# Splitting the last batch of an edge stage in two, and moving the joins of the last three batches from ScalarE to VectorE

**Trace summary.** How to read it: one execution, slowest core, us unless ns; L and a number is a source line. 1 busy time by engine, 2 the same in 40 slices (tenths; PEclk the granted TensorE clock), 3 DMA queues, 4 the chain that set the end, 5 groups by cost and what they waited for, 6 DMA issues and landing times. The chain is left out here.

```text
span 2792.5 us, 49119 instructions
## 1 busy us (share of the span) xinstructions
PE 1744.4 (62%) x11035; PEld 1537.9 (55%) x11035; DVE 2347.7 (84%) x5622; ACT 1284.0 (46%) x4592; POOL 1944.6 (70%) x2030
## 2 busy tenths in 40 slices
PE   1967646656666666666577646556656666666566
PEld 1855446555566555655455446555556665565444
DVE  7977668888898888888687678888888888888588
ACT  0037614444444444444577614444444444444555
POOL 2636677777777777777277677777777777777276
PEclk8579957777767677777699967887777677777655
DMA  5539886666666666665277776666666666665311
GB/s 135 89 142 356 320 230 184 185 184 184 185 184 184 185 182 185 186 186 166 70 275 277 277 212 185 184 185 185 185 185 184 184 185 185 183 184 164 121 47 37
DMA packets 386053, 512.90 MB, mean 184 GB/s; under 512 B 74933, under 2 KB 297835, under 8 KB 373268
## 3 DMA queue, kind: packets, MB, share of 16 engines
q0 software_dynamic: 101952, 328.62, 37.8%
q1 hardware_dynamic: 274712, 179.39, 22.0%
q10 hardware_dynamic: 9104, 1.86, 0.4%
HBM read 382.63 MB, written 142.96 MB: 188 GB/s over the span
## 5 line engine op out<-in xcount | busy, mean ns | idle before, releaser
L1248 POOL DMA_INDIRECT g_rows<-node_kv,edge_key_sb x1564 | 1481.9, 947 | 482.7 <-issue 466.4
L1428 ACT ACTIVATE acc<-g_ps_sum 128x127 f32 x1564 | 413.0, 264 | 680.3 <-DVE g_gained L1360 547.9
L1489 PE MATMUL g_ps_q<-g_qw,g_hot_t 128*128 128x128 f32 x3128 | 620.0, 359 | 53.9 <-DMA g_qw<-node_q 53.9
L1489 PEld LDWEIGHTS g_ps_q<-g_qw,g_hot_t 128*128 128x128 f32 x3128 | 577.7, 272 | 60.2 <-DMA g_qw<-node_q 55.1
L1432 ACT ACTIVATE acc<-acc,g_gained,g_scale x1564 | 600.0, 384 | 2.2 <-issue 1.2
L1478 PE MATMUL g_ps_sum<-g_hot,g_rows 128*128 128x128 f32 x3128 | 580.2, 353 | 0.0
L1478 PEld LDWEIGHTS g_ps_sum<-g_hot,g_rows 128*128 128x128 f32 x3128 | 557.0, 270 | 0.1
L1282 DVE TENSOR_TENSOR g_rows<-g_rows,g_ps_q 128x512 f32<-128x512 f32 (+1 forms) x446 | 263.8, 609 | 140.1 <-DMA g_rows<-node_kv,edge_key_sb 114.6
L1512 PE MATMUL g_ps_a<-g_ends,head_of_row 112*8 112x56 f32 x224 | 34.4, 246 | 506.0 <-DVE g_alpha L1317 506.0
L1512 PEld LDWEIGHTS g_ps_a<-g_ends,head_of_row 112*8 112x8 f32 x224 | 13.5, 87 | 524.1 <-issue 524.1
L1445 ACT ACTIVATE g_exp_t<-g_shifted 112x128 f32<-112x128 f32 x112 | 34.6, 309 | 426.8 <-DVE g_shifted L1301 426.8
(11 more groups left out here) (249 smaller groups left out, 2875.2 us busy)
## 6 DMA issues: line engine op xcount, KB each, us to landing
g_qw<-node_q SPq DMA_DIRECT2D x1564, 64.0 KB
g_rank_row<-edge_rank SPq DMA_DIRECT2D x110, 448.0 KB
g_rows<-node_kv,edge_key_sb POOLq DMA_INDIRECT x1564
node_agg<-n_agg SPq DMA_DIRECT2D x24, 256.0 KB, 2.3
node_rows<-node_x SPq DMA_DIRECT2D x2, 1792.0 KB
node_q<-l_blank_q SPq DMA_DIRECT2D x1, 3200.0 KB
node_q<-n_q_sb,node_slot POOLq DMA_INDIRECT x112
node_kv<-n_kv,node_id POOLq DMA_INDIRECT x112
```

Source lines behind the costliest of these rows:

```text
L1248: g_.indirect_dma_start(out=rows[b % U][:, g, :], out_offset=None, in_=scratch["kv"][:, :], in_offset=bass.IndirectOffsetOnAxis(ap=tab["ke ...
L1428: a.activation(acc[:, bass.ds(w + 1, P - 1)], ps_sum[q % BANKS][:, n, 1:P], ACT.Copy).then_inc(s["copied"], 1)
L1489: ins = t.matmul(ps_q[q % BANKS][:, n, :], hot_t[b % 2][:, g, :], qw[b % 2][:, g, :], start=True, stop=True)
```

**Timings so far.**

| | us |
|---|---|
| median of 3 runs | 2794.91 (2793.76 to 2797.79) |
| the profiled execution | 2794.18, span 2792.5 |
| DVE (VectorE) busy | 2347.7, 84% |
| POOL (GpSimd) busy | 1944.6, 70% |
| PE (TensorE) busy | 1744.4, 62% |
| ACT (ScalarE) busy | 1284.0, 46% |
| L1428, ACT's copy of the sums, 1564 times | 413.0, mean 264 ns |
| L1432, ACT's join, 1564 times | 600.0, mean 384 ns |

**Task.**

```python
k_j, q_i, v_j = (k[src], q[dst], v[src])
kw = rel_apply(k_j, etype, Watt)
a = (kw * q_i).sum(-1) * pri[:, etype].T / SQRT_D
amax = jax.ops.segment_max(a, dst, num_segments=n)
ex = jnp.exp(a - amax[dst])
den = jax.ops.segment_sum(ex, dst, num_segments=n)
alpha = ex / (den[dst] + 1e-16)
m = rel_apply(v_j, etype, Wmsg)
agg = jax.ops.segment_sum(alpha[..., None] * m, dst, num_segments=n)
out = jax.nn.silu(typed_linear(agg.reshape(n, HID), ntype, Wa))
```

**Modification.** The last 12 tiles of a layer become two batches, one of 8 and one of 4, so that an edge stage has 57 batches and its loop one step more. The seam flags (which edges of a tile begin a new target) lie in a table by batch of 14 tiles; those of the last batch lie on higher partitions there, and ScalarE copies them to a tile of their own that starts at partition 0. For the last three batches (14, 8 and 4 tiles) ScalarE makes only the copies, and VectorE makes the joins, a group of four tiles at a time, one group behind the gains; it loads the window starts into registers of its own for that.

```diff
+TAIL = 3
 EDGE_TILES = -(-E // P)
-SIZES = (G,) * (B - 1) + (EDGE_TILES - (B - 1) * G,)
+LAST = 4
+SIZES = (G,) * (B - 1) + (EDGE_TILES - (B - 1) * G - LAST, LAST)
...
+        def seam_of(b):
+
+            m, first = SIZES[b] * H, FIRST[b] % G * H
+            return last_seam if first else tab["seam"][0:m, FIRST[b] // G, :]
...
             @block.vector
             def _(dve):
                 v = nc.vector
+                regs = [dve.alloc_register(f"dve_window{l}_{k}") for k in range(G)]
...
+                def joins(b, k):
+
+                    q = GROUP[b] + k
+                    for n, g in enumerate(FOURS[b][k]):
+                        w, tile = windows(dve, regs, b, g), FIRST[b] + g
+                        dve.wait_ge(s["gained"], q + 1)
+                        dve.wait_ge(s["copied"], tile + 1)
+                        dve.wait_ge(s["joined"], tile)
+                        at = acc[:, bass.ds(w, 1)]
+                        v.scalar_tensor_tensor(out=at, in0=at, scalar=scale[b % 2][:, 0, g:g + 1], in1=gained[q % BANKS][:, n:n + 1],
+                                               op0=ALU.mult, op1=ALU.add).then_inc(s["joined"], 1)
...
                     if has(old, 1):
                         gains(old, 1)
+                        if old >= BATCHES - TAIL:
+                            joins(old, 0)
                     if mid is not None:
                         joined_tops(mid)
                         messages(mid)
...
                     if has(old, 2):
                         gains(old, 2)
+                        if old >= BATCHES - TAIL:
+                            joins(old, 1)
                     if new is not None:
                         scores(new)
                     if has(old, 3):
                         gains(old, 3)
+                        if old >= BATCHES - TAIL:
+                            joins(old, 2)
+                    if old is not None and old >= BATCHES - TAIL:
+                        joins(old, len(FOURS[old]) - 1)
...
                         a.activation(acc[:, bass.ds(w + 1, P - 1)], ps_sum[q % BANKS][:, n, 1:P], ACT.Copy).then_inc(s["copied"], 1)
+                        if b >= BATCHES - TAIL:
+                            continue
...
                 def flags(b):
-                    m = SIZES[b] * H
+                    m, first = SIZES[b] * H, FIRST[b] % G * H
                     if b >= 1:
                         act.wait_ge(s["alpha"], b)
-                    a.activation(same[0:m, :], tab["seam"][0:m, b, :], ACT.Relu, bias=c["ones"][0:m, 0:1]).then_inc(s["flags"], 1)
+                    of_batch = tab["seam"][first:first + m, FIRST[b] // G, :]
+                    if first:
+                        a.activation(last_seam[:, :], of_batch, ACT.Copy).then_inc(s["last_seam"], 1)
+                    a.activation(same[0:m, :], of_batch, ACT.Relu, bias=c["ones"][first:first + m, 0:1]).then_inc(s["flags"], 1)
```

More of the change, by code:

```diff
@@ L1183, in edge_stage @@
         same = sb("same", [GH, P + 1], BF16)
+        last_seam = sb("last_seam", [LAST * H, P + 1], BF16)
         scale = [sb(f"scale{u}", [P, 2, G]) for u in range(2)]
@@ L1206, in loaded @@
             return 16 * sum(max(n - EARLY, 0) if late else min(n, EARLY) for n in SIZES[b % U:b + 1:U])
+        def seam_of(b):
+            m, first = SIZES[b] * H, FIRST[b] % G * H
+            return last_seam if first else tab["seam"][0:m, FIRST[b] // G, :]
         def windows(engine, regs, b, g):
             if g == 0:
-                at, n = FIRST[b] // G * NB, SIZES[b]
+                at, n = FIRST[b] // G * NB + FIRST[b] % G, SIZES[b]
                 engine.reg_load(regs[0:n], tab["w0"][0:1, at:at + n])
@@ L1296, in own_maxima @@
                     dve.wait_ge(s["score_t"], b + 1)
-                    v.tensor_tensor_scan(fwd[0:m, :], tab["seam"][0:m, b, 0:P], score_t[0:m, :], -BIG, ALU.add, ALU.max).then_inc(s["chain"], 1)
+                    seam = seam_of(b)
+                    if FIRST[b] % G:
+                        dve.wait_ge(s["last_seam"], 1)
+                    v.tensor_tensor_scan(fwd[0:m, :], seam[:, 0:P], score_t[0:m, :], -BIG, ALU.add, ALU.max).then_inc(s["chain"], 1)
                     dve.wait_ge(s["chain"], b * CHAIN + 1)
-                    v.tensor_tensor_scan(top[0:m, ::-1], tab["seam"][0:m, b, 1:P + 1][:, ::-1], fwd[0:m, ::-1], -BIG, ALU.add, ALU.max).then_inc(s["chain"], 1)
+                    v.tensor_tensor_scan(top[0:m, ::-1], seam[:, 1:P + 1][:, ::-1], fwd[0:m, ::-1], -BIG, ALU.add, ALU.max).then_inc(s["chain"], 1)
                     dve.wait_ge(s["chain"], b * CHAIN + 2)
@@ L1310, in own_shares @@
                     dve.wait_ge(s["chain"], b * CHAIN + 3)
-                    v.tensor_tensor_scan(total[0:m, ::-1], tab["seam"][0:m, b, 1:P + 1][:, ::-1], upto[0:m, ::-1], -BIG, ALU.add, ALU.max).then_inc(s["chain"], 1)
+                    v.tensor_tensor_scan(total[0:m, ::-1], seam_of(b)[:, 1:P + 1][:, ::-1], upto[0:m, ::-1], -BIG, ALU.add, ALU.max).then_inc(s["chain"], 1)
                     dve.wait_ge(s["chain"], b * CHAIN + 4)
```

**Outcome.** Change in run time: +0.89%.

The change makes the kernel slower: 2819.41 us (2815.35 to 2823.43) against 2794.41 of the kernel before in runs beside it, ratio 1.0089, 95% interval 1.0078 to 1.0101. The forecast was slower, 2807.5 us with a range up to 2814.5: the direction held and the size did not, 25 us in place of 12.6. The profiled execution took 2817.75 us, with a span of 2816.0, 23.5 more than before.

The account below looks back on a forecast made before the run. VectorE's chain for the last batches was taken to bound each layer's end: 26.8 us in place of 20.5, plus 6.3 a layer, 12.6 in all, giving 2807.5 us, range 2800.5 to 2814.5; slower had chance 0.83.

Parts of the forecast that it names:

- ScalarE's work behind the last shares: End of a layer: ScalarE's leg from 2603.85 to 2614.24, 12 pairs of copy and join being 6.1 us, is removed.
- the last gather: End of a layer: issued at 2580.84 us, more than 30 us before the last join, so VectorE's chain sets the end.
- loading the window starts of a layer: VectorE, end of a layer: putting 26 window starts into registers costs about 2.1 us.
- two passes, without joins: VectorE's chain for the last 8 and 4 tiles: two passes of about 9.1 and 8.0 us.
- scores of the last four tiles, and gains: End of a layer: the scores of the last four tiles add 0.65 us.
- 26 joins and the register loads: VectorE, end of a layer: 26 joins one after another, about 5.7 us, and loading window starts, about 2.1.
- last shares to the end of the last gain: End of a layer: 1.2 us from the last shares to the last gain.
- the way out: End of a layer, behind the last shares: 1.2 us until the last gain.
- the price of a join: VectorE: 0.2 us each as dependent small operations, some more for a changing address; about 5.7 us for 26.
- two passes as two durations side by side: VectorE's chain, walked twice at a layer's end, counted as passes of about 9.1 and 8.0 us.
- The strongest case for a faster kernel: Joins and register loads fall into VectorE's waits; the end comes about 2 us sooner a layer, 2791 us; faster 0.07.

**Why the prediction was wrong: right sign, half the size.**

**The main cause.** The last 12 tiles of a layer went from one pass of VectorE's chain (from the second one-hot to the shares of the softmax) to two, and a pass gets only a little shorter with fewer tiles: 10.15 us for 12 tiles before, and with the split alone 9.54 for 8 and 9.11 for 4. With the split alone, all joins left on ScalarE, the kernel took 2812.35 us against 2798.79, ratio 1.0046, and the way from the first one-hot of the last 12 tiles to the next stage grew from 21.0 us by 5.9 and 5.6, of the 10.0 that the full change adds in each layer. The joins on VectorE are the second cause: with the last batch undivided and only the joins moved, the kernel took 2807.48 us, ratio 1.0029, and 4.4 and 4.3 us more in a layer. The two add up to 10.3 and 9.9.

**What held.** The prediction said that the change costs time at the end of each layer, that nothing of the next stage hides it, and that it counts twice: the ends of the two layers are 20.0 of the 23.5 us between the profiled executions. It said that ScalarE's work behind the last shares goes away: what stands there fell from 10.9 us to 5.55. It said that the last gather is not what the end waits for: it is now issued at 2599.10 us, 4.7 us later as counted from the second one-hot of the batch of 14, and the product that needs it still waited for TensorE (0.36 us) and not for the rows. Its 2.1 us for loading the window starts of a layer held too: the loads take 2.3 us.

**The terms of the sum.** The prediction added up 26.8 us from the first of the two one-hots to the last join; 30.6 were measured in layer 2 with the full change. Term by term, the joins counted with the waits at them:

| term | predicted | measured |
|---|---|---|
| two passes, without joins | 17.1 | 15.6 |
| scores of the last four tiles, and gains | 0.65 | 0.8 |
| 26 joins and the register loads, as far as they stand in the line | 7.8 | 11.3 |
| last shares to the end of the last gain | 1.2 | 2.9 |

The errors in part cancelled: the passes were set 1.5 us too long, the joins and the way out 5.2 too short.

**The step that failed first: the price of a join.** The prediction took 0.2 us, the spacing of small dependent operations of VectorE, plus a little: 5.7 us for 26. A join takes 0.45 us from start to start. Two parts of that were isolated. With the waits for gains and copies once a group the spacing was 0.35 us; with fixed addresses and all waits it was 0.35 as well. So two waits and the address from a register are worth 0.1 us each; if the two add, 0.25 is left for the join itself (0.22 us of operation), but no run took both away. The Trainium skill, Advanced Engine Details and Errata, Miscellaneous Facts, gives 50 to 100 ns for a sequencer's reading of a semaphore; the 0.10 us for two waits is 50 ns for each and agrees with the low end of it.

**The second: the way out.** The prediction allowed 1.2 us from the last shares to the last gain and gave no source for it. It is 2.75 us to the start of the gain. TensorE sums the last four tiles only after the small product that spreads the shares, and does it at a granted clock of 0.50, its 1.2 GHz level; eight matmuls take 2.08 us. The kernel before already had 2.8 us from the last shares to the next gain, at the same granted clock, so the trace before could have given the term.

**The third: two passes as two durations side by side.** Without its waits for ScalarE a pass is as short as predicted (9.1 and 8.0 us) or shorter, so this step does not explain the 30.6; it explains why the prediction gave nearly all of the cost to the joins. By its terms the split alone would have cost about 0.5 us a layer (an estimate: 17.1, 0.65, 1.2 and four pairs of copy and join at 0.51, against 20.5) and the joins the rest. The split alone cost 5.8 on average. VectorE is not alone in its chain. With the split alone the second one-hot waited 1.64 us for ScalarE's copy of the scale, which stands behind its copies and joins of the older batch; 0.78 went to the seam flags that ScalarE copies, and 0.61 and 0.50 to ScalarE's exponential of the joined maxima, which stands behind joins too. With the joins off ScalarE these waits, 3.5 us, are gone.

**How the two causes fit together.** In layer 2 the joins and register loads of the full change take 9.1 us of VectorE's line ahead of the last shares. In that place the split alone has the 3.5 us of waits for ScalarE and 0.9 us of waits for TensorE's small product (0.45 in each pass). So the full change comes out only 4.4 us above the split alone in that layer, and 4.1 in the other. Behind the last shares the two are alike, 5.55 and 5.61 us.

**The strongest case for a faster kernel** was that joins and register loads would fall into VectorE's waits. Some 4.4 us of them do, and it does not help: the split alone is already slower without a single join on VectorE.

**What stays open.** The prediction put all of the change at the ends of the layers. In the profiled executions 3.5 us of the 23.5 lie outside them, 2.8 of them from the end of layer 1 to the last batches of layer 2. That stretch was longer than before in every kernel: by 1.0 us with the split alone, 1.1 with the joins alone, 2.2 with the full change and waits once a group, 3.9 with fixed addresses. Nothing in the traces explains it, and with one trace for each kernel it can't be told from the spread of executions, 8 us between the fastest and the slowest of the full change. Between the medians the full change is 25.0 us slower, 5.0 more than its ends of layers; the split alone is 13.6 slower with 12.5 at its ends, and the joins alone 8.7 with 8.4.

**What to carry to other kernels.**

Before a batch is split to shorten the end of a pipeline, list which steps of its chain shrink with the batch: here the one-hot fell from 1.75 us for 12 tiles to 0.68 for 4, while a scan went from 0.42 to 0.41 and the reciprocal from 0.95 to 0.94, so that with the split alone 9.1 us of second pass and 2.4 us of waiting before it were paid for 5.3 us behind it. Sum such a chain over every engine that it crosses, with the hand-overs, not over the busiest alone. Price an operation that is moved by its own waits and its own addresses: here 0.45 us in place of 0.2. And look where moved work lands on the engine that carries the chain, ahead of what others wait for or behind it: with the last batch undivided, ten joins between the last shares and the next gain moved that gain from 2.8 to 4.4 us after the shares. Whether another place for them would have won time was not measured.

**What the runs showed of the hardware.**

The length of VectorE's scans and of its reciprocal hardly depends on the number of partitions: 421 and 407 ns, 952 and 941 ns, with 112 and 32 of them. An operation on 8 partitions takes 0.16 us with 14 elements and 0.15 us with 4, so nearly all of it is there whatever the size. The Trainium skill, VectorE: DVE Perf Modes, in its section on the TRN2 errata, says that operations of VectorE that read from SBUF pay a fixed cost for each instruction, which many small tiles pay each time; the 0.16 and 0.15 us agree.

An operation of VectorE on 128x1 elements, 0.22 us long, starts 0.45 us after its like when its address comes from a register and it has three waits, and 0.35 us when either two waits or the register are taken away. For each address from a register VectorE's sequencer has an operation of 46 ns of its own.

Loading window starts into VectorE's registers took its sequencer 1.33 us for 14 of them, 0.60 for 8 and 0.35 for 4, about 0.1 us for each further one. It held VectorE up by 1.45 us ahead of the first join of the batch of 14; the profile put that wait down to a copy by ScalarE that had long been done.

Eight matmuls of 128x128 took TensorE 1.16 us at a granted clock of 1.00 and 2.08 us at 0.50, in the same code and at the same place of layer 1 in two kernels. That moved the end of the layer by about 1 us.
